# A three-stage decoder kernel on one core: the copy of V moved to the front of its attention step, the feed-forward's input rows split bank by bank, and a one-column sigmoid ahead of each pair

## The chip, the cores and the metric

The kernel runs on one core of one Trainium2 chip. The metric is the device time of one execution, in microseconds; lower is better. Engines are called by the names that the profile uses: PE (TensorE, matmuls), PEld (its weight loads), DVE (VectorE), ACT (ScalarE), POOL (GpSimd), SP (the queue that issues the transfers).

## The reference, cut to what matters

```python
# x: 16 batches x 256 rows x 512; everything in fp32
x = layernorm(x + attention(x))          # 16 heads of 128, causal softmax
x = layernorm(x + retention(x, ctx))     # cross stage, gated
x = layernorm(x + ffn(x))

def attention(x):                        # per batch and head
    q, k, v = x @ W_Q + b_Q, x @ W_K + b_K, x @ W_V + b_V
    z = softmax(mask(q @ k.T / sqrt(128))) @ v
    return sum_over_heads(z @ W_O) + b_O

def ffn(x):                              # weights quantised to -1, 0, 1
    x1, x2 = x @ ternary(w1).T, x @ ternary(w2).T      # 512 -> 1408
    return (sigmoid(x1) * x2) @ ternary(w3).T          # 1408 -> 512
```

## The kernel before, in words

Every engine has its own instruction stream, written out by hand, and semaphores tie the streams together. A wait for the n-th event of a semaphore is written `wait_ge(s, after(n))`. Each engine works its stream strictly in order, so an instruction that waits holds everything behind it on that engine. Matmul operands are split into a high and a low part (`_hi`, `_lo`), and a product is two or three matmuls. The high part is usually written by ACT (a copy with rounding out of PSUM), the low part by DVE (PSUM minus the high part).

**Attention.** Four groups of four heads, and within a group the 16 batches; a batch has four steps, `h` = 0 to 3, one head each. PE does in `attend(b)` for each step: the scores of step h, the queries of the next step (12 matmuls of 256 columns), `mix` of the step before (probabilities times V, five matmuls), the keys of the next step (12 of 256), then one larger piece (12 matmuls of 512: at h = 0 the second tile of V, `values(b, 1)`; at h = 1 and 2 the output projection of the batch before; at h = 3 the first tile of V of the next batch), and last three transposes of the probabilities. Before `mix(b, 0)`, which PE does in step h = 1, it waits for three things: the low part of the transposed probabilities (`s_ptlo`), both copies of V that DVE makes (`s_vlo`), and the low part of an earlier z (`s_zlo`).

V is made in two pieces in the same PSUM bank. ACT and DVE split the first piece at h = 0 (`v_hi`, `v_lo`). The second piece is for the diagonal block alone; DVE copies it whole (`v_all`, line 1128) in step h = 1. DVE's order in a step is: `pt_split` (pt_lo, line 1152), `row_max` (two reductions over the scores, line 1137), then at h = 0 and 1 `v_split`, at h = 2 and 3 `add_output` (line 1164), then `normalise`, the low part of the queries, of z, and of the keys.

**Feed-forward.** Eight pairs of batches, 512 rows each, and 11 chunks `f` of the hidden width. `up(p, f)` is 16 matmuls (line 814): for m = 0 and 1 (w1 and w2), for the four chunks c of the input width, with xt2_hi and with xt2_lo. ACT takes the sigmoid of one bank (`sig`, line 1081), DVE multiplies it by the other (`hid`, line 1481), ACT makes hid_hi (line 1084), DVE makes hid_lo (line 1256), and `down(p, f)` (line 827) is eight matmuls that add into four banks. PE does up(f) before down(f - 1). In the first pair DVE also makes the ternary weights of chunk f + 1 in chunk f (`ternary`, lines 1383 and 1386).

The input of the next pair is transposed by PE at the end of a pair: `rows_3(p + 1, 0)` ahead of down(p, 9), into banks 2 and 3, and `rows_3(p + 1, 1)` ahead of down(p, 10), into banks 0 and 1. ACT then makes xt2_hi, one instruction for two banks (line 968), and DVE makes xt2_lo, again one for two banks (line 1256; the page prints both tiles as xt_hi and xt_lo). Each half `j` of the pair has four chunks of 256 columns; bank a of its two holds the chunks 2a and 2a + 1. `up(p, 0)` and `up(p, 1)` begin with a wait for both halves. The bank of half 1 and chunk pair a is the bank that up(p, 0) writes for m = a.

ACT runs pairs 0 to 6 in a hardware loop, and pair 7 is written out behind it. The table load that a sigmoid needs is in no line of the kernel: the compiler puts it in.

Of the kernel before, what the change touches and what calls it, by code (L numbers as in the profile page):

```python
# [12 lines left out]
F32 = mybir.dt.float32  # L13
# [35 lines left out]
def after(events):  # L49


    return events + 1
# [67 lines left out]
def decoder_kernel(nc, t, out):  # L120
    with ExitStack() as ctx:
        def sb(name, shape, dt=F32, scope=ctx):
            return scope.enter_context(nc.sbuf_tensor(name, shape, dt))

        def sem(name):
            return ctx.enter_context(nc.semaphore(name))
# [100 lines left out]
        xt2_hi = sb("xt2_hi", [P, 2, CH, SEQ], F32R, ffn)  # L227
        xt2_lo = sb("xt2_lo", [P, 2, CH, SEQ], F32R, ffn)
        f_w = sb("f_w", [P, 3 * FC, 512], F32R, ffn)
        hid = sb("hid", [P, 2, 512], F32, ffn)  # L230
        hid_hi = sb("hid_hi", [P, 2, 512], F32R, ffn)
        hid_lo = sb("hid_lo", [P, 2, 512], F32R, ffn)
# [14 lines left out]
        def step_after(b, h):  # L247
# [22 lines left out]
        names = ("s_bo s_bn s_aggr s_var s_rdev s_mean s_xn s_xt s_xthi s_xtlo s_ctxhi s_ctxlo s_xq s_xqhi s_xqlo s_xs "  # L270
                 "s_g s_ghi s_glo s_whsplit s_wh s_araw s_ahi s_alo s_back s_xv s_xvhi s_xvlo s_xo s_gate s_relu "
                 "s_yc s_ys s_wy s_wyt s_wythi s_wytlo s_xout s_res s_gohi s_golo s_abs s_ones "
                 "s_tot s_totps s_thr s_neg s_fw s_up s_sig s_hid s_hhi s_hlo s_down s_y3 s_y3n s_yout").split()
        (s_bo, s_bn, s_aggr, s_var, s_rdev, s_mean, s_xn, s_xt, s_xthi, s_xtlo, s_ctxhi, s_ctxlo, s_xq, s_xqhi, s_xqlo, s_xs,
         s_g, s_ghi, s_glo, s_whsplit, s_wh, s_araw, s_ahi, s_alo, s_back, s_xv, s_xvhi, s_xvlo, s_xo, s_gate,
         s_relu, s_yc, s_ys, s_wy, s_wyt, s_wythi, s_wytlo, s_xout, s_res, s_gohi, s_golo, s_abs, s_ones,
         s_tot, s_totps, s_thr, s_neg, s_fw, s_up, s_sig, s_hid, s_hhi, s_hlo, s_down, s_y3, s_y3n,
         s_yout) = later = tuple(sem(n) for n in names)

        block = ctx.enter_context(nc.Block())  # L280

# [230 lines left out]
        def _(pe):  # L512
# [290 lines left out]
            def up(p, f, first):  # L803
                if first:
                    pe.wait_ge(s_fw, after(3 * f + 2))
                if f >= 2:
                    pe.wait_ge(s_hid, after(FC * p + f - 1))
                else:
                    pe.wait_ge(s_xtlo, after(2 * p + 2 * BATCH + 2))
                for m in range(2):  # L810
                    for c in range(CH):
                        w = f_w[:, 3 * f + m, c * P:(c + 1) * P]
                        for i, x in enumerate((xt2_hi, xt2_lo)):
                            mm = pe.matmul(bank[f % 2 * 2 + m].rearrange("p (j n) -> p j n", j=2), w, x[:, :, c, :],  # L814
                                           start=(c == 0 and i == 0), stop=(c == CH - 1 and i == 1),
                                           skip_group_check=True)
                mm.then_inc(s_up, 1)
# [39 lines left out]
        def _(act):  # L857
# [109 lines left out]
            def split_banks(hi, base, done):  # L967
                nc.scalar.copy(hi, psum[:, base:base + 2, :]).then_inc(done, 1)
# [52 lines left out]

            def xt2_split(p, j):
                act.wait_ge(s_xt, after(2 * p + 2 * BATCH + j + 1))
                split_banks(xt2_hi[:, j, :, :].rearrange("p (a c) n -> p a (c n)", a=2), 2 - 2 * j, s_xthi)

            def relu(p, k):
                act.wait_ge(s_gate, after(4 * p + k + 1))
# [60 lines left out]
                keep_rows(2 * BATCH + j, xn2, j, 0)  # L1088

            def pass_3(p, more):  # L1090
                for f in range(FC):
                    hidden(p, f)
                    if more and f in (6, 7):
                        keep_rows(2 * p + 2 * BATCH + 2 + f - 6, xn2, f - 6, p + 1)
                if more:
                    for j in range(2):
                        xt2_split(p + 1, j)
# [6 lines left out]
        def _(dve):  # L1104
# [104 lines left out]
            def attend(b):  # L1209
                for h in range(GH):  # L1210
                    later_step = not (b.start and b.first and h == 0)
                    more = not (b.end and h + 1 == GH)
                    stats_too = isinstance(b.hg, int) and b.hg == GROUPS - 1 and not b.first and not b.end
                    if later_step:
                        pt_split(*step_before(b, h))
                    row_max(b, h)
                    if h < TPB:
                        v_split(b, h)
                    elif b.end:
                        if h == GH - 1:  # L1220
                            add_output(b.prev(), 0)
                    elif not (b.start and b.first):
                        add_output(b.prev(), h - TPB)
                    normalise(b, h)
                    if more:
                        qk_lo(*step_after(b, h), 0)
                    if stats_too and h == GH - 1:
                        row_stats_1(b.prev(), 0)
                    if later_step:
                        z_split(*step_before(b, h))  # L1230
                    if more:
                        qk_lo(*step_after(b, h), 1)
                    if stats_too and h == GH - 1:
                        row_stats_1(b.prev(), 1)
                        keep_stats_1(b.prev())
                    for u in SPLIT_FIRST[h] if b.first else ():
                        split_w(b.hg, u)
                    for u in SPLIT_LAST[h] if b.last and not b.end else ():
                        split_w(b.hg + 1, u)
# [15 lines left out]
            def minus(out_ap, a, hi, done):  # L1255
                nc.vector.tensor_tensor(out=out_ap, in0=a, in1=hi.bitcast(F32), op=ALU.subtract).then_inc(done, 1)  # L1256
# [111 lines left out]
            def norm_3(p, j):  # L1368
# [8 lines left out]
                    dve.wait_ge(s_back, after(n + BATCH - 1))  # L1377
                normal_rows(1, TPB * n, xn2, j)

            def ternary(u):  # L1380
                m = u % 3
                dve.wait_ge(s_fdma[u % RING], (u // RING + 1) * 16)
                nc.vector.tensor_scalar(f_neg[:, u % 2, :], f_raw[:, u % RING, :], thr[:, 1, m:m + 1], None,
                                        ALU.is_lt).then_inc(s_neg, 1)
                dve.wait_ge(s_neg, after(u + 1))
                nc.vector.scalar_tensor_tensor(out=f_w[:, u, :], in0=f_raw[:, u % RING, :],
                                               scalar=thr[:, 0, m:m + 1], in1=f_neg[:, u % 2, :],
                                               op0=ALU.is_gt, op1=ALU.subtract).then_inc(s_fw, 1)
# [37 lines left out]
            def pass_2(p, more):  # L1426
                group_stats(p, 0)
                group_stats(p, 1)
                group_norm(p, 0)
                gated(p, 0)  # L1430
                group_norm(p, 1)
                if more:
                    xv_low(p + 1, 0, 0)
                    xv_low(p + 1, 0, 1)
                    norm_2(p + 1, 0)
                gated(p, 1)
                group_stats(p, 2)
                if more:
                    xt_low(2 * p + BATCH + 2, 0, 2, xt_hi, xt_lo)
                group_stats(p, 3)  # L1440
                group_norm(p, 2)
                if more:
                    xv_low(p + 1, 1, 0)
                    xv_low(p + 1, 1, 1)
                group_norm(p, 3)
                wyt_low(p, 0)
                gated(p, 2)
                if more:
                    norm_2(p + 1, 1)
                wyt_low(p, 1)  # L1450
                gated(p, 3)
                if not more:
                    norm_3(0, 0)
                residual(p, 0)
                wyt_low(p, 2)
                residual(p, 1)
                if not more:
                    norm_3(0, 1)
                wyt_low(p, 3)
                residual(p, 2)  # L1460
                if not more:
                    for u in range(2):
                        ternary(u)
                if more:
                    xt_low(2 * p + BATCH + 3, 1, 2, xt_hi, xt_lo)
                else:
                    xt_low(2 * BATCH, 0, 2, xt2_hi, xt2_lo)
                residual(p, 3)

            with dve.Fori(0, PAIRS - 1) as p:  # L1470
# [33 lines left out]
                    nc.vector.tensor_scalar(y3[:, i, :], y3[:, i, :], bn[:, i, 0:1], rdev[:, i, 0:1],  # L1504
                                            ALU.subtract, ALU.mult).then_inc(s_y3n, 1)

            xt_low(2 * BATCH + 1, 1, 0, xt2_hi, xt2_lo)
            ternary(2)

            def pass_3(p, first, more):  # L1510
                for f in range(FC):
                    if first and f + 1 < FC:
                        for m in range(3):
                            ternary(3 * (f + 1) + m)
                    hidden(p, f)
                    hidden_low(p, f)
                    if not first and f < 4:
                        (last_stats, last_rows)[f // 2](p - 1, f % 2 * 2)
                    if more and f in (4, 5):
                        norm_3(p + 1, f - 4)  # L1520
                if more:
                    for j in range(2):
                        xt_low(2 * p + 2 * BATCH + 2 + j, j, 2 - 2 * j, xt2_hi, xt2_lo)
                last_sums(p)

            dve.wait_ge(s_rdev, after(S2))
# [69 lines left out]
```

## Time and profile before

| | us |
|---|---|
| median of 3 runs | 2834.83 (2834.72 to 2836.89) |
| the profiled execution | 2837.33 |
| its span, first to last instruction | 2835.2 |
| PE busy | 2737.5 |
| DVE busy | 1545.4 |
| ACT busy | 1213.4 |
| POOL busy | 395.6 |

The span is cut into three stages: attention ends near 1890 us, the cross stage near 2310 us, the feed-forward near 2825 us. In a row of the timeline the first number is the start in us from the start of the span, the second the duration in us. Matmuls overlap, so a matmul's duration is not what it adds to the time: the distance between starts is.

### The profile page before, as it was taken

What the parts mean: (1) busy time and instruction counts of PE and PEld (TensorE: products, weight loads), DVE (VectorE), ACT (ScalarE), POOL (GpSimd) and SP (SyncE); (2) the same over time, 40 slices, a digit from 0 to 9 for tenths busy, and PEclk for the clock granted to TensorE, in tenths of its full rate; (3) what the DMA queues carried; (4) which work ended last, traced back from release to release, by engine and by line L of the source; (5) the groups of instructions that cost most, each with busy time, mean ns of one, the idle gap of its engine ahead of it and who ended that gap; (6) DMA issues with size and microseconds to landing.
All of it is one profiled execution on the core that took longest, in us unless ns stands there. A gap on an engine that the chain in (4) does not pass through costs nothing.

```text
span 2835.2 us, 51056 instructions
## 1 busy us (share of the span) xinstructions
PE 2737.5 (97%) x17266; PEld 2445.7 (86%) x17266; DVE 1545.4 (55%) x4206; ACT 1213.4 (43%) x3742; POOL 395.6 (14%) x282
## 2 busy tenths in 40 slices
PE   8999999999999999999999999989899989999998
PEld 7999998899999899999999999979788877888876
DVE  5444446544444644444555555556688876444344
ACT  5444445444444544444554444435333322232231
POOL 3112120101101010110101010015312200000000
PEclk9999999999999999999999999999899999999999
DMA  4111111000001100000110000013100012000000
GB/s 149 34 50 33 45 46 64 30 19 28 19 28 33 65 29 19 28 19 29 55 41 28 19 28 19 11 64 119 45 22 30 30 52 71 15 15 15 15 15 30
DMA packets 45433, 106.57 MB, mean 38 GB/s; under 512 B 5168, under 2 KB 13616, under 8 KB 45104
## 3 DMA queue, kind: packets, MB, share of 16 engines
q1 hardware_dynamic: 45360, 105.62, 11.3%
q8 instruction: 43, 0.70, 0.1%
q14 instruction: 30, 0.25, 0.0%
HBM read 97.21 MB, written 8.39 MB: 37 GB/s over the span
## 4 chain that ended last, share of the span: by engine, by line
PE 71%; issue 20%; DVE 6%; ACT 2%; POOL 1%; DMA 0%; DVEq 0%; POOLq 0%; ACTq 0%
PE psum L516 21%; PE psum L517 21%; PE psum L518 21%; PE psum L561 3%; PE psum L572 2%; PE psum L552 2%; DVE psum L1137 1%; DVE v_all L1128 1%; PE psum L623 1%; ACT pt_hi L900 1%; DVE y_raw L1403 1%; PE psum L728 1%; DVE y_raw L1397 0%; DVE negmax L1137 0%; DVE xn L1275 0%
## 5 line engine op out<-in xcount | busy, mean ns | idle before, releaser
L516 PE MATMUL psum<-x_hi,w_hi 128*128 128x256 f32 x2048 | 600.8, 293 | 8.5 <-DVE w_lo L1107 8.5
L517 PE MATMUL psum<-x_lo,w_hi 128*128 128x256 f32 x2048 | 580.1, 283 | 1.3 <-issue 1.3
L518 PE MATMUL psum<-x_hi,w_lo 128*128 128x256 f32 x2048 | 581.0, 284 | 0.0
L516 PEld LDWEIGHTS psum<-x_hi,w_hi 128*128 128x128 f32 x2048 | 392.3, 192 | 8.5 <-POOLq L403 8.5
L517 PEld LDWEIGHTS psum<-x_lo,w_hi 128*128 128x128 f32 x2048 | 392.6, 192 | 1.7 <-issue 1.7
L1152 DVE TENSOR_TENSOR pt_lo<-psum,pt_hi 128x256 fp32r<-128x256 f32 x256 | 108.7, 424 | 519.2 <-ACT pt_hi L900 519.2
L518 PEld LDWEIGHTS psum<-x_hi,w_lo 128*128 128x128 f32 x2048 | 391.5, 191 | 0.0
L814 PE MATMUL psum<-xt_hi,f_w 128*128 128x512 f32 x704 | 277.4, 394 | 7.9 <-DVE xt_lo L1256 6.2
L412 POOL CAST x_hi<-x_raw 128x1024 fp32r<-128x1024 f32 x63 | 65.6, 1041 | 1544.8 <-PE psum L518 1537.1
L899 ACT COPY pt_all<-psum 128x128 f32<-128x128 f32 x256 | 68.4, 267 | 496.0 <-PE psum L561 495.9
L814 PE MATMUL psum<-xt_lo,f_w 128*128 128x512 f32 x704 | 275.7, 392 | 0.0
L1111 DVE SCALAR_TENSOR_TENSOR k_lo<-psum,bias_all,k_hi 128x256 fp32r<-128x256 f32 x256 | 123.9, 484 | 236.2 <-ACT k_hi L878 236.2
L890 ACT ACTIVATE probs<-psum,negmax 128x128 f32<-128x128 f32 x256 | 94.1, 368 | 266.4 <-DVE negmax L1137 266.4
L516 PE MATMUL psum<-w_hi,z_hi 128*128 128x512 f32 x512 | 201.9, 394 | 2.3 <-DVE z_lo L1111 1.1
L517 PE MATMUL psum<-w_lo,z_hi 128*128 128x512 f32 x512 | 201.3, 393 | 0.0
L516 PE MATMUL psum<-w_hi,x_hi 128*128 128x512 f32 x512 | 201.1, 393 | 0.0
L517 PE MATMUL psum<-w_lo,x_hi 128*128 128x512 f32 x512 | 201.0, 393 | 0.0
L518 PE MATMUL psum<-w_hi,z_lo 128*128 128x512 f32 x512 | 200.8, 392 | 0.0
L518 PE MATMUL psum<-w_hi,x_lo 128*128 128x512 f32 x512 | 200.3, 391 | 0.0
L876 ACT ACTIVATE k_all<-psum,bias_all 128x128 f32<-128x128 f32 x256 | 94.4, 369 | 185.8 <-PE psum L518 185.7
L1137 DVE CUSTOM_DVE_ANT_0 psum<-psum,mask 128x128 f32<-128x128 f32 (+1 forms) x512 | 171.9, 378 | 0.9 <-PE psum L518 0.9
L1481 DVE TENSOR_TENSOR hid<-psum,sig 128x512 f32<-128x512 f32 x88 | 60.8, 691 | 200.6 <-ACT sig L1081 200.6
(167 smaller groups left out, 6644.9 us busy)
## 6 DMA issues: line engine op xcount, KB each, us to landing
x_raw<-in_xT SPq DMA_DIRECT2D x64, 512.0 KB, 3.5
w_raw<-in_w_attn SPq DMA_DIRECT2D x64, 256.0 KB, 2.8
ctx_raw<-in_ctxT SPq DMA_DIRECT2D x32, 512.0 KB, 3.3
w_abs<-in_w_abs SPq DMA_DIRECT2D x64, 132.0 KB, 2.1
f_raw<-in_w_ffn SPq DMA_DIRECT2D x33, 256.0 KB, 2.8
acc<-in_x SPq DMA_DIRECT2D x16, 512.0 KB, 4.8
out<-y SPq DMA_DIRECT2D x32, 256.0 KB, 2.1
wgo_raw<-in_w_gate SPq DMA_DIRECT2D x1, 1024.0 KB, 4.8
```

Source lines behind the costliest of these rows:

```text
L412: nc.gpsimd.tensor_copy(hi, x_raw[:, b.slot, :]).then_inc(s_xhi, 1)
L516: pe.matmul(out_ap, lh, rh, start=first, stop=False, skip_group_check=True)
L517: pe.matmul(out_ap, lh, rl, start=False, stop=False, skip_group_check=True)
L518: return pe.matmul(out_ap, ll, rh, start=False, stop=last, skip_group_check=True)
L561: mm = pe.transpose(ps_pt[:, i * P:(i + 1) * P], probs[:, i * P:(i + 1) * P], ident[:, :])
L814: mm = pe.matmul(bank[f % 2 * 2 + m].rearrange("p (j n) -> p j n", j=2), w, x[:, :, c, :], start=(c == 0 and i == 0), stop=(c == CH - 1 an ...
L876: nc.scalar.activation(all_ap[:, :], (ps_k if part else ps_q)[:, 0:P], ACT.Identity, bias=bias_of(b, part, h))
L890: nc.scalar.activation(probs[:, 0:P], ps_s[:, 0:P], ACT.Exp, bias=negmax[:, 0:1], scale=-1.0, accum_out=rowsum[:, 0:1])
L899: nc.scalar.copy(pt_all[:, :], ps_pt[:, SEQ:KEYS])
L1111: nc.vector.scalar_tensor_tensor(out=out_ap, in0=ps, scalar=bias_ap, in1=hi_ap.bitcast(F32), op0=ALU.add, op1=ALU.subtract).then_inc(done, 1)
L1137: nc.vector.tensor_tensor_reduce(s, s, mask[:, SEQ - (qt + 1) * P:SEQ], -SCALE, 3e38, ALU.add, ALU.min, negmax[:, qt:qt + 1]).then_inc(s_m ...
L1152: nc.vector.tensor_tensor(out=pt_lo[:, :], in0=ps_pt[:, 0:SEQ], in1=pt_hi[:, :].bitcast(F32), op=ALU.subtract).then_inc(s_ptlo, 1)
```

## The change

Three edits.

- Attention, DVE: the copy `v_all` comes first in step h = 1, ahead of `pt_split` and `row_max`. Its wait, for the last matmul of values(b, 1), moves with it.
- Feed-forward, all eight pairs: xt2_hi and xt2_lo are each made by two instructions of one bank (512 columns) in place of one of two banks (1024). Each has its own event on two new semaphores, `s_x2hi` and `s_x2lo`. PE no longer waits for everything at the start of up(p, 0) and up(p, 1): it waits before chunk 0 of up(p, 0) for bank 0 of the second half, and before chunk 2 for bank 1. The first half is covered by these, since DVE works in order.
- Feed-forward, ACT: each pair begins with a sigmoid of one column of a constant into a tile `primer` that nothing reads. It waits for nothing.

```diff
+        primer = sb("primer", [P, 1], F32, ffn)
...
 def up(p, f, first):
                 if f >= 2:
                     pe.wait_ge(s_hid, after(FC * p + f - 1))
-                else:
-                    pe.wait_ge(s_xtlo, after(2 * p + 2 * BATCH + 2))
                 for m in range(2):
                     for c in range(CH):
+                        if f == 0 and m == 0 and c % 2 == 0:
+                            pe.wait_ge(s_x2lo, after(4 * p + 2 + c // 2 + 1))
...
             def xt2_split(p, j):
                 act.wait_ge(s_xt, after(2 * p + 2 * BATCH + j + 1))
-                split_banks(xt2_hi[:, j, :, :].rearrange("p (a c) n -> p a (c n)", a=2), 2 - 2 * j, s_xthi)
+                for a in range(2):
+                    nc.scalar.copy(xt2_hi[:, j, 2 * a:2 * a + 2, :].rearrange("p c n -> p (c n)"), bank[2 - 2 * j + a]
+                                   ).then_inc(s_x2hi, 1)
...
             def pass_3(p, more):
+                nc.scalar.activation(primer[:, :], ident[:, 0:1], ACT.Sigmoid)
                 for f in range(FC):
                     hidden(p, f)
...
+                    if h == 1:
+                        v_split(b, 1)
                     if later_step:
                         pt_split(*step_before(b, h))
                     row_max(b, h)
-                    if h < TPB:
-                        v_split(b, h)
+                    if h == 0:
+                        v_split(b, 0)
+                    elif h == 1:
+                        pass
                     elif b.end:
...
+            def xt2_low(p, j):
+                for a in range(2):
+                    dve.wait_ge(s_x2hi, after(4 * p + 2 * j + a + 1))
+                    minus(xt2_lo[:, j, 2 * a:2 * a + 2, :].rearrange("p c n -> p (c n)"), bank[2 - 2 * j + a],
+                          xt2_hi[:, j, 2 * a:2 * a + 2, :].rearrange("p c n -> p (c n)"), s_x2lo)
...
                 else:
-                    xt_low(2 * BATCH, 0, 2, xt2_hi, xt2_lo)
+                    xt2_low(0, 0)
...
-            xt_low(2 * BATCH + 1, 1, 0, xt2_hi, xt2_lo)
+            xt2_low(0, 1)
...
                     for j in range(2):
-                        xt_low(2 * p + 2 * BATCH + 2 + j, j, 2 - 2 * j, xt2_hi, xt2_lo)
+                        xt2_low(p + 1, j)
```

## Rows read from the trace of the kernel before

**Rows 1.** The waits of PE: us in total, times, longest.

```profile
PE psum L516 <- DVE v_all L1128: 21.3, 62, 0.3
...
PE psum L814 <- DVE xt_lo L1256: 6.2, 8, 2.5
...
PE psum L827 <- DVE hid_lo L1256: 5.1, 7, 1.0
...
PE psum L814 <- DVE f_w L1386: 1.7, 3, 0.7
```

**Rows 2.** The timeline of PE over two attention steps: start, duration, [idle before].

```profile
1009.10 0.39 PE L552 MATMUL psum<-k_all,q_all 128*128 128x128 f32 x2
...
1016.22 0.39 PE L552 MATMUL psum<-k_all,q_all 128*128 128x128 f32 x2
...
1018.74 0.38 PE L516 MATMUL psum<-pt_hi,v_hi 128*128 128x256 f32 x1 [0.34 <-DVE v_all L1128]
...
1023.92 0.39 PE L552 MATMUL psum<-k_all,q_all 128*128 128x128 f32 x2
```

**Rows 3.** The timeline around one copy of V: PE, ACT and DVE.

```profile
1015.65 0.40 PE L518 MATMUL psum<-w_hi,x_lo 128*128 128x512 f32 x1
...
1016.58 0.38 ACT L900 CAST pt_hi<-psum 128x256 fp32r<-128x256 f32 x1
...
1016.99 0.42 DVE L1152 TENSOR_TENSOR pt_lo<-psum,pt_hi 128x256 fp32r<-128x256 f32 x1 [2.34 <-ACT pt_hi L900]
...
1017.92 0.69 DVE L1128 COPY v_all<-psum 128x512 f32<-128x512 f32 x1
```

**Rows 4.** The timeline at step h = 1 of the last batch.

```profile
1862.04 0.35 PE L516 MATMUL psum<-pt_hi,v_hi 128*128 128x256 f32 x1 [0.32 <-issue]
```

**Rows 5.** The timeline from one feed-forward pair to the next.

```profile
2379.60 1.02 ACT L968 CAST xt_hi<-psum 128x1024 fp32r<-128x1024 f32 x1 [0.70 <-PE psum L623]
...
2380.65 1.23 DVE L1256 TENSOR_TENSOR xt_lo<-psum,xt_hi 128x1024 fp32r<-128x1024 f32 x1 [0.49 <-ACT xt_hi L968]
...
2381.00 0.39 PE L827 MATMUL psum<-f_w,hid_lo 128*128 128x512 f32 x1
2381.79 2.48 DVE L1493 TENSOR_TENSOR y<-psum,acc 128x512 f32<-128x512 f32 x4
2381.93 0.50 PE L814 MATMUL psum<-xt_hi,f_w 128*128 128x512 f32 x1 [0.54 <-DVE xt_lo L1256]
2382.27 0.39 PE L814 MATMUL psum<-xt_lo,f_w 128*128 128x512 f32 x1
```

**Rows 6.** Groups of ACT, 2100 to 2835 us: busy, mean ns.

```profile
L1035 ACT CAST wyt_hi<-psum 128x512 fp32r<-128x512 f32 x24 | 14.1, 586 | 40.6 <-PE psum L728 40.6
```

**Rows 7.** The sigmoid's line: duration min/median/max in ns, first and last start.

```profile
L1081 ACT ACT_TABLE_LOAD  x7: 1283/1283/1283, 2319.5 to 2703.2; - x7
```

**Rows 8.** The timeline of a pair's front: its table load and its first down.

```profile
2385.96 1.28 ACT L1081 ACT_TABLE_LOAD   x1 [5.34 <-PE psum L814]
...
2389.10 0.39 PE L814 MATMUL psum<-xt_lo,f_w 128*128 128x512 f32 x1
...
2390.18 0.49 PE L827 MATMUL psum<-f_w,hid_hi 128*128 128x512 f32 x1 [0.69 <-DVE hid_lo L1256]
```

**Rows 9.** The timeline in the last pair: PE's first up and first down.

```profile
2762.63 0.50 PE L814 MATMUL psum<-xt_hi,f_w 128*128 128x512 f32 x1 [0.54 <-DVE xt_lo L1256]
...
2770.02 0.39 PE L827 MATMUL psum<-f_w,hid_hi 128*128 128x512 f32 x1
```

**Rows 10.** The timeline of the first pair: first up, and DVE's hid of f = 0 and 4.

```profile
2312.77 0.77 PE L814 MATMUL psum<-xt_hi,f_w 128*128 128x512 f32 x1 [2.45 <-DVE xt_lo L1256]
...
2321.43 0.69 DVE L1481 TENSOR_TENSOR hid<-psum,sig 128x512 f32<-128x512 f32 x1 [4.07 <-ACT sig L1081]
...
2343.59 0.69 DVE L1481 TENSOR_TENSOR hid<-psum,sig 128x512 f32<-128x512 f32 x1
```

**Rows 11.** Busy time of a stretch: engines, then PEclk, DMA share, GB/s.

```profile
2311.70:2318.40 6.70, 5.63 (x13) 4.46 (x14) 5.51 (x9) 0.61 (x1) 0.00 (x0) 0.51 0.34 111
```

More of the change, by code:

```diff
@@ L272, in decoder_kernel @@
                  "s_yc s_ys s_wy s_wyt s_wythi s_wytlo s_xout s_res s_gohi s_golo s_abs s_ones "
-                 "s_tot s_totps s_thr s_neg s_fw s_up s_sig s_hid s_hhi s_hlo s_down s_y3 s_y3n s_yout").split()
+                 "s_tot s_totps s_thr s_neg s_fw s_up s_sig s_hid s_hhi s_hlo s_down s_y3 s_y3n s_yout s_x2hi s_x2lo").split()
         (s_bo, s_bn, s_aggr, s_var, s_rdev, s_mean, s_xn, s_xt, s_xthi, s_xtlo, s_ctxhi, s_ctxlo, s_xq, s_xqhi, s_xqlo, s_xs,
@@ L277, in decoder_kernel @@
          s_tot, s_totps, s_thr, s_neg, s_fw, s_up, s_sig, s_hid, s_hhi, s_hlo, s_down, s_y3, s_y3n,
-         s_yout) = later = tuple(sem(n) for n in names)
+         s_yout, s_x2hi, s_x2lo) = later = tuple(sem(n) for n in names)
         block = ctx.enter_context(nc.Block())
```

## The prediction

> **What bounds the kernel now.** I read the busy times first (the table above): PE is at work 2737.5 of 2835.2 us, 97%, DVE, the next, 55%. So the time is PE's work plus the moments in which PE waits, and what matters is which of these waits the edits reach. The second view is therefore PE's list of waits [rows 1]. Three of its lines belong to the edited places: DVE's copy v_all, 62 waits; xt_lo at the head of `up`, 8; hid_lo ahead of `down`, 7. The list counts only idle time; a matmul's tail overlaps its successor, and the first matmul after a pause is spaced wider. So the third view is the timeline of PE, and I price each wait there by distances between starts.
>
> All sums are against the profiled execution (2837.33 us, span 2835.2). The median is 2834.83, so the saving is taken off that.
>
> **Edit 1, v_all to the step's front.** PE's work is the same in each of the four steps of a batch. The step h = 0 goes from 1009.10 to 1016.22, 7.12 us; the step h = 1 from 1016.22 to 1023.92, 7.70 us, and holds the pause that v_all ends [rows 2]. I read the step distance at all 62 waits: nine give 7.70, the others 7.71 or 7.72. The wait costs 7.71 - 7.12 = 0.59 us, not the 0.34 that is listed as idle. In batch 63 the same instruction waits 0.32 us [rows 4]; the profile calls it "issue", but it is the same place and length, and I count it as a 63rd case.
>
> Why does PE wait? `mix(b, 0)` needs pt_lo and v_all. pt_lo is done at 1016.99 + 0.42 = 1017.41. v_all comes last, from 1017.92 to 1018.61, because row_max stands before it; PE goes on at 1018.74 [rows 2, 3]. The copy's own input is there much earlier: the last matmul of values(b, 1) starts at 1015.65 and lasts 0.40, to 1016.05 [rows 3].
>
> Moved to the front, v_all can start near 1016.10 and ends near 1016.79. pt_lo can't start before 1016.96, when ACT's pt_hi ends (1016.58 + 0.38), and started at 1016.99 [rows 3]. So the copy fills DVE's wait for ACT, which is listed as 2.34 us idle, with about 0.2 us to spare, and pt_lo and row_max stay where they are. What is queued behind the new wait on DVE is pt_lo and then row_max. PE takes mix(b, 0) up at 1018.74 - 0.59 = 1018.15 at the earliest, so pt_lo may slip by 0.7 us before anything is lost. After the edit step h = 1 has less DVE work behind the scores than h = 2, which has an add_output of the same size there and no PE wait. I therefore take the whole wait away: 62 x 0.59 + 0.59 = **37.2 us**. Batch 0 lies in the start-up, where weights arrive late: between nothing and 0.6 us; I take nothing.
>
> **Edit 2, rows split by bank.** The wait at the front of a pair: the last matmul of down starts at 2381.00, the first of up at 2381.93, the next at 2382.27 [rows 5]. The spacing without a wait is (2389.10 - 2382.27) / 30 = 0.228 us [rows 5, 8]. So 0.93 - 0.23 = 0.70, and 0.34 - 0.23 = 0.11 for the restart: 0.81 us, in pairs 1 to 7. The list agrees: 6.2 = 2.45 + 7 x 0.54.
>
> Now in halves. ACT starts at 2379.60. A copy of one bank takes 0.59 by its nearest row [rows 6], so bank 0 is there at 2380.19. DVE was free from 2380.16 (2380.65 less 0.49 idle) [rows 5]. Its half takes 0.69 like v_all [rows 3]: 2380.22 to 2380.91, and PE may go on near 2380.96 (today 0.05 after DVE's end). PE is ready at 2381.00 + 0.23 = 2381.23. Margin 0.27 us; the wait goes. Chunk 2 is needed four matmuls later, at 2382.14; bank 1 is done on DVE near 2381.53 (four such operations in a row took 2.48, so 0.62 apart) [rows 5]. The two waits now stand inside `up`, already met. I take 7 x 0.81 = **5.7 us**; the bounds are 0 and 5.7.
>
> A split pays the start of an operation twice. By the rows, two halves on DVE end 0.62 + 0.69 = 1.31 after the start against 1.23: 0.08 more, 16 times, under PE's work except once in the first pair. The Trainium skill ("VectorE: DVE Perf Modes", section on the TRN2 errata) speaks against splitting: each instruction pays a fixed cost that a larger one pays once. By its formula for fp32 two halves cost 0.16 us more than the whole, which is an estimate; DVE would be free 0.1 us later in each pair, and the wait would still go. The 0.69 us of the trace agrees with that formula.
>
> **Edit 3, the primer.** The compiler has put a table load of 1.283 us ahead of the sigmoid, seven times for eight pairs: once in each pass of ACT's loop [rows 7]. It runs after the wait for up(p, 0), at 2385.96, so the first sigmoid of the pair, and hid_lo behind it, come 1.28 us late, and the first down waits [rows 8]. The last pair, which has no load, is the comparison without it: from the first up to the first down 2770.02 - 2762.63 = 7.39 us [rows 9], against 2390.18 - 2381.93 = 8.25 [rows 5, 8]. With 0.11 for the restart that is 0.97 us. With the primer ahead, the load goes where the primer is: behind the last xt2_hi, near 2380.85, to 2382.15, then a sigmoid of one column, between nothing and 0.59 us. ACT's next work comes at 2385.96, so 3 us are spare and it costs nothing. Pairs 1 to 6: 6 x 0.97 = **5.8 us**. The seventh load is in the first pair.
>
> **The first pair.** Here PE waits 2.45 us at the front [rows 10]. DVE was idle for xt_hi, so the first half of xt2_lo is done 1.02 - 0.59 = 0.43 earlier through ACT and 1.23 - 0.69 = 0.54 through DVE [rows 5, 6]: `up` starts 0.97 earlier. Less the 0.08 of the other half, which stands ahead of DVE's last residual of the cross stage: 0.9. The load takes 1.28 out of the way to hid(0). From there DVE sets the pace in this pair: its hid go from 2321.43 to 2343.59 in four chunks, 5.54 us each [rows 10], while 24 matmuls take 5.47, and PE has three waits for f_w [rows 1]. DVE's start, hid(0), moves by 0.9 + 1.28 = **2.2 us**, and PE follows it. Bounds 0.9 and 2.2, if the clock is as before.
>
> **Sum.** 37.2 + 5.7 + 5.8 + 2.2 = 50.9. Span 2784.3, median 2834.83 - 50.9 = **2783.9 us**, 1.8% less.
>
> **The rivals.**
>
> *The split does not clear the wait, or the load does not move.* For: the margin at the pair's front is only 0.27 us, made up of a copy and two hand-overs that this trace does not show in this place. Against: the rows above. If the wait stays whole, 5.7 us are missing: 2789.6. If the load stays at the first real sigmoid, 5.8 + 1.3 are missing: 2791. Together 2796.
>
> *The clock.* At the first pair's front PE waits 2.45 us [rows 10], and over 2311.70 to 2318.40 the granted clock is 0.51 [rows 11], so the lower level, 1.2 GHz. 13 matmuls stand there, 5.63 / 13 = 0.433 us each, so 13 x (0.433 - 0.228) = 2.7 us are the clock's. If the shorter pause leaves the clock up, 2.7 more are saved: 2781.2. It can also fall in another place of the stage changes, which moves the time the other way by as much: 2786.6. The Trainium skill ("TensorE: Matmul & The Clock Gate", Part 1) says that the monitor runs free of the kernel, so that the same pause may cost or not. The three times of before, 2.2 us apart, fit that.
>
> *Another wait takes v_all's place.* PE meets the scores' operands, pt_lo and z_lo in the same step. If v_all ahead of pt_lo made mix(b, 0) wait for pt_lo as long, attention would keep its 37.2 us: 2821. The condition is a pt_lo that is 1.3 us late (0.7 spare + 0.59). Against: the copy's input is complete 0.94 us before pt_lo starts [rows 3].
>
> *Slower.* The same mechanism further on: DVE stands in the new wait until values(b, 1) is finished, and the step cannot go on without pt_lo. Each batch then loses pt_lo's delay less 0.7 us. It is slower than before by over 0.2% once that is above 0.59 + (13.7 + 5.7) / 63 = 0.90, a delay of 1.6 us; with 2 us the time is 2834.8 + 63 x (1.3 - 0.59) - 13.7 = 2866. The wait would have to end at 1017.9, and nothing in the trace holds values(b, 1) that long.
>
> **How the numbers follow.** 0.2% (5.7 us) is about what a measurement of this kernel can tell from no change. All edits as written: 0.73. One of edits 2 and 3 without its gain, or only part of it: 0.16. Both: 0.03. The clock is spread over all of these. More saved than the sum, from the start-up and the clock together: 0.05. v_all's wait replaced, no measurable change beyond the 13.7 us of the feed-forward: 0.02, half of it within 0.2%. Slower: 0.01. The range for 8 in 10 reaches down by the clock (2.7), batch 0 (0.6) and the distance of before's runs from each other (2.2), to 2778.4, and up to the case of one edit lost (2789.6 or 2791), to 2790.5. Faster 0.98, same 0.01, slower 0.01.
>
> **What would show each step.** PE's list of waits without v_all, all steps at 7.12, batches 28.5 us apart instead of 29.1; v_all starting 0.05 after values(b, 1) and ending ahead of pt_lo. No xt_lo wait at pairs 1 to 7, and matmuls 0.228 apart across the two new waits. Seven table loads, each right behind the last xt2_hi, and no hid_lo wait but the last of 0.98. Pairs (2762.63 - 2381.93) / 6 - 0.81 - 0.97 = 61.7 us apart [rows 5, 9]. The forecast is wrong if pt_lo or z_lo appear in PE's list in v_all's place, if the load stands behind the primer's place, or if the clock falls in a stretch where it was full.

## The result and the profile after

The changed kernel takes 2786.53 us (median of four runs, 2784.2 to 2787.67), against 2835.74 us for the kernel before, timed beside it: the ratio is 0.9825, with a 95% interval of 0.9808 to 0.9842. That is faster by 49.2 us. The forecast was 50.9 us less and 2783.9 us, with a range of 2778.4 to 2790.5. The time lies in the range, and its sign and size are as forecast. The profiled execution spans 2785.2 us, 50.0 less than before.

PE's list of waits in the changed kernel (us in total, times, longest), for the lines that stood there before:

```profile
PE psum L815 <- DVE xt_lo L1264: 1.5, 1, 1.5
PE psum L815 <- DVE f_w L1400: 1.3, 2, 0.7
...
PE psum L828 <- DVE hid_lo L1264: 0.9, 1, 0.9
```

These answer to [rows 1]. v_all is gone, xt_lo is down from eight waits to the one of the first pair, hid_lo from seven to the one of the last chunk.

The timeline around one copy of V, to be read beside [rows 3]:

```profile
993.50 0.40 PE L519 MATMUL psum<-w_hi,x_lo 128*128 128x512 f32 x1
...
993.94 0.69 DVE L1132 COPY v_all<-psum 128x512 f32<-128x512 f32 x1 [1.44 <-PE psum L519]
994.07 0.39 PE L553 MATMUL psum<-k_all,q_all 128*128 128x128 f32 x2
...
994.84 0.42 DVE L1156 TENSOR_TENSOR pt_lo<-psum,pt_hi 128x256 fp32r<-128x256 f32 x1 [0.21 <-ACT pt_hi L901]
...
996.08 0.28 PE L517 MATMUL psum<-pt_hi,v_hi 128*128 128x256 f32 x1
```

The copy starts 0.04 after the last matmul of values(b, 1) ends, is done 0.21 before pt_lo can start, and PE goes into mix(b, 0) without a pause: the matmul ahead of it starts at 995.96. The forecast had 0.05 and 0.2.

The timeline from one feed-forward pair to the next, beside [rows 5, 8]:

```profile
2337.16 1.08 ACT L1026 CAST xt_hi<-psum 128x512 fp32r<-128x512 f32 x2 [0.66 <-PE psum L624]
...
2337.78 1.29 DVE L1264 TENSOR_TENSOR xt_lo<-psum,xt_hi 128x512 fp32r<-128x512 f32 x2 [0.33 <-ACT xt_hi L1026]
...
2338.26 1.28 ACT L1094 ACT_TABLE_LOAD   x1
2338.60 0.40 PE L828 MATMUL psum<-f_w,hid_lo 128*128 128x512 f32 x1
2338.83 0.39 PE L815 MATMUL psum<-xt_hi,f_w 128*128 128x512 f32 x1
2339.06 0.39 PE L815 MATMUL psum<-xt_lo,f_w 128*128 128x512 f32 x1
...
2339.55 0.20 ACT L1094 ACTIVATE primer<-ident 128x1 f32<-128x1 f32 x1
```

PE passes from down to up at its usual spacing. The table load runs right behind the last xt2_hi, and the one-column sigmoid takes 0.20. Both edits do what they say.

**Where the 50.0 us of the span come from.** I cut both timelines of PE at the same matmuls: the scores of batch 0's step h = 2; those of batch 63's step h = 2; the transposes rows_3(0, 0); the first up of pair 1; the end. Below are their starts in us, then what each stretch is shorter by.

```
                          before     after     shorter by
batch 0, step 2            32.80     30.44       2.36
batch 63, step 2         1865.68   1825.94      37.38
rows_3(0, 0)             2303.20   2263.36       0.10
first up of pair 1       2381.93   2338.83       3.26
end of the span          2835.2    2785.2        6.90
```

Attention was forecast at 37.2 and gave 37.4. The first pair with the front of pair 1 was forecast at 2.2 + 0.81 = 3.0 and gave 3.3. Pairs 1 to 7 were forecast at 6 x (0.81 + 0.97) = 10.7 and gave 6.9. Almost 4 us are missing there, and the start-up gave 2.4 where the forecast took nothing. So the sum is better than its parts.

The missing part is the same in every pair. Pairs were 63.45 us apart and should be 61.67; they are 62.25 apart (2338.83, 2401.05, 2463.30, and so on). From the first up to the first down it is 7.28, as forecast. The rest lies in down, in every chunk: from the first of eight downs to the next matmul behind them it is 1.86 us, against 1.81 before. The matmuls themselves are longer. The group of down with hid_hi in the changed kernel (min/median/max in ns):

```profile
L828 PE MATMUL psum<-f_w,hid_hi x352: 392/396/498, 2281.7 to 2773.5; 128*128 128x512 f32 x176
```

and in the kernel before:

```profile
L827 PE MATMUL psum<-f_w,hid_hi x352: 389/389/504, 2323.6 to 2823.4; 128*128 128x512 f32 x176
```

With hid_lo the median is 395 against 389. These are the same matmuls, on the same data, at the full clock: it is 1.00 over 2300 to 2770 us in the changed kernel, and over 2330 to 2825 us before. Nothing in the forecast accounts for 7 ns more in each. Two theories: the new tile `primer`, declared ahead of hid, hid_hi and hid_lo, has moved down's operands in memory (A); or ACT and DVE now work at other moments relative to PE (B).

### The profile page after: what moved, and what is told of

Same layout as the page of the kernel before. It is cut to its first block, busy times and chain, and to the rows that moved or that the text cites. A ratio compares the mean times of both kernels' runs of the same rounds, so it can differ in the third digit from the quotient of the medians.

```text
span 2785.2 us, 51122 instructions
## 1 busy us (share of the span) xinstructions
PE 2719.4 (98%) x17266; PEld 2440.8 (88%) x17266; DVE 1552.5 (56%) x4222; ACT 1208.6 (43%) x3766; POOL 395.9 (14%) x282
## 4 chain that ended last, share of the span: by engine, by line
PE 76%; issue 19%; DVE 3%; ACT 1%; POOL 1%; DMA 0%; DVEq 0%; SPq 0%; POOLq 0%; ACTq 0%
PE psum L517 22%; PE psum L518 22%; PE psum L519 22%; PE psum L562 3%; PE psum L553 2%; PE psum L573 2%; PE psum L624 1%; DVE y_raw L1417 1%; PE psum L729 1%; DVE y_raw L1411 0%; DMA w_raw<-in_w_attn 0%; DVE xn L1283 0%; DVE xv_lo L1264 0%; POOL rdev L464 0%; DVE bn_raw L1175 0%
```

## The experiments

The kernel before was timed beside each of them. Its median was 2837.33 beside e1 to e4, 2835.15 beside e5, e6 and e8, 2834.92 beside e7 and e9, and 2834.47 beside e10. "Pairs" is the distance between first ups in pairs 1 to 7. Where a kernel is said to be e1 with or without something, the tile `primer` lies behind all others in it, as in e1.

**e1_tile_last: the tile behind all others.**

```diff
-        primer = sb("primer", [P, 1], F32, ffn)
         hid = sb("hid", [P, 2, 512], F32, ffn)
...
         y3 = sb("y3", [P, 4, DIM], F32, ffn)
+        primer = sb("primer", [P, 1], F32, ffn)
```

> The changed kernel with the one-column tile allocated behind all other feed-forward tiles instead of ahead of hid, hid_hi, hid_lo and y3, so that these lie where they lay before the change. The instructions are the same. Theory A (placement: the tile shifts the operands of down, and its matmuls start 0.2325 us apart instead of 0.2275): the median duration of a down matmul returns from 396 to 389 ns, eight downs take 1.82 us instead of 1.86, pairs are 61.7 us apart instead of 62.25, and the time falls by 4 to 5 us, to about 2782. Theory B (the other phase of ACT's and DVE's work against PE, which the change brings, makes the matmuls slower): nothing changes, 62.25 and 2786.5.

Measured: 2782.5 us (2780.53 to 2785.06; ratio 0.9814, 0.9801 to 0.9828), span 2778.7, pairs 61.64. Down in this kernel:

```profile
L828 PE MATMUL psum<-f_w,hid_hi x352: 387/389/499, 2279.4 to 2767.0; 128*128 128x512 f32 x176
```

Theory A's numbers, all of them. 61.64 is also what the forecast's sum for a pair gives (61.67).

**e2_tile_only: the kernel before, with the unused tile.**

```diff
         f_w = sb("f_w", [P, 3 * FC, 512], F32R, ffn)
+        primer = sb("primer", [P, 1], F32, ffn)
```

> The kernel before with an unused tile of one column allocated in the place that the change gives it, and nothing else. Theory A (placement): down matmuls 396 ns instead of 389, pairs 64.0 us apart instead of 63.45, the time 4 to 5 us longer, about 2840. Theory B (phase): nothing changes, 63.45 and 2835.7.

Measured: 2839.89 us, ratio 1.0014 (1.0005 to 1.0023), pairs 63.97 instead of 63.45. The median of down is 396 ns with hid_hi and 395 with hid_lo. A declaration that no instruction uses costs 2.6 us by the medians (the interval of the ratio allows 1.4 to 6.5), and 0.52 us in each pair by the trace. Theory B is out: here ACT and DVE do what they did before.

**e3_v_only: the V copy's move alone, in the kernel before** (the hunk of `attend` in the change).

> The kernel before with the V copy's move alone. If the sum over the edits holds, attention gives all of its part: no v_all wait, every step 7.12 us, 37.4 us from batch 1 on and 2.4 us in the start-up, so about 2796, with pairs 63.45 us apart as before. Rival: the three edits lean on each other (the clock, the first pair) and the part of attention is under 37 or over 42 us.

Measured: 2796.63 us, ratio 0.9864 (0.9849 to 0.9879), no v_all wait, steps of 7.11 and 7.12. From batch 0's step h = 2 (30.33) to batch 63's (1824.56) it takes 1794.2 us, against 1832.9 before: 38.7. The edits add up: this one gives 40.7 us, and from here to e1, which has all three and the tile out of the way, it is another 14.1, for the 13.7 that the forecast gave the feed-forward.

**e4_no_primer: e1 without the one-column sigmoid.**

```diff
-                nc.scalar.activation(primer[:, :], ident[:, 0:1], ACT.Sigmoid)
```

> The kernel of e1 less the one-column sigmoid (the tile stays, behind all others). The table load goes back to the first real sigmoid: first up to first down 8.25 us instead of 7.28 in pairs 1 to 6, a hid_lo wait of 0.69 in each, pairs 62.65 us apart, 5.8 us plus 1.3 for the first pair more than e1. Rival: with the rows ready earlier the load no longer delays the first down, and the time is that of e1.

Measured: 2789.36 us, 6.9 more than e1; pairs 62.63, 0.99 more; first up to first down 8.10 instead of 7.25. Its list of waits has hid_lo as before the change:

```profile
PE psum L828 <- DVE hid_lo L1263: 5.1, 7, 1.0
```

The price of the table load was read rightly: 0.97 per pair forecast, 0.99 measured. The split alone does not hide the load.

**e5_one_wait: e1 with one wait for all pieces.**

```diff
+                elif f == 0:
+                    pe.wait_ge(s_x2lo, after(4 * p + 4))
                 for m in range(2):
                     for c in range(CH):
-                        if f == 0 and m == 0 and c % 2 == 0:
-                            pe.wait_ge(s_x2lo, after(4 * p + 2 + c // 2 + 1))
```

> The kernel of e1 with PE waiting for all four pieces of xt2_lo ahead of chunk 0, in place of a wait per chunk pair; the split by bank stays. In the changed kernel's trace DVE ends the last piece at 2339.07, and PE starts the pair's first up at 2338.83. If the waits per chunk matter, PE waits about 0.3 us in pairs 1 to 7 and pays 0.1 for the restart: 7 x 0.4 = 2.8 us, about 2785.3, pairs 62.05 us apart. Rival: the split alone has cleared the wait, and the time is that of e1, 2782.5, pairs 61.64.

Measured: 2784.71 us against e1's 2782.5 (ratios 0.9827 and 0.9814, intervals that overlap), span 2782.4 against 2778.7. The trace decides: pairs are 62.11 apart, 0.47 more than in e1, where 0.4 was expected. The timeline of PE and DVE in this kernel:

```profile
2397.96 1.29 DVE L1264 TENSOR_TENSOR xt_lo<-psum,xt_hi 128x512 fp32r<-128x512 f32 x2 [0.30 <-ACT xt_hi L1026]
...
2398.75 0.39 PE L828 MATMUL psum<-f_w,hid_lo 128*128 128x512 f32 x1
2399.31 0.50 PE L815 MATMUL psum<-xt_hi,f_w 128*128 128x512 f32 x1 [0.17 <-DVE xt_lo L1264]
```

PE stands until DVE's second half ends at 2399.25. So of the 0.81 us at a pair's front, the split by bank brings 0.34 and the wait per chunk 0.47. The idle column shows 0.17 for it. From start to start it is 0.56 instead of 0.23, and the matmul after that comes 0.33 later instead of 0.23; together 0.43.

**e6_one_more and e6_two_more: more DVE work at the step's front.**

```diff
+                    for i in range(2):
+                        nc.vector.tensor_reduce(spare[:, i:i + 1], ps_v[:, :], AX_X, ALU.add)
                     nc.vector.tensor_copy(v_all[:, b.slot, :], ps_v[:, :]).then_inc(s_vlo, 1)
```

This is e1 with two more; e6_one_more has `range(1)`.

> The kernel of e1 with one more DVE operation on V's bank ahead of v_all in step h = 1 (a sum over 512 columns into a spare column; extra work). It takes about 0.62 to 0.69 us, so pt_lo starts about 0.45 later and ends near the equivalent of 1017.87, before PE's 1018.15: if the spare of 0.7 us that the prediction gives is right, nothing is lost, 2782.5, steps of 7.12. Rival: the front of the step is already tight, and each of the 63 steps gets 0.4 us longer: 2808.

> As e6_one_more with two more operations: pt_lo ends near the equivalent of 1018.5, 0.35 us after PE is there. With the spare of 0.7 us the step h = 1 takes about 7.5 to 7.6 us, 63 x 0.45 = 28 us more than e1, about 2810, and PE's list of waits has pt_lo in it some 62 times. Rival: the spare is larger than 1.2 us, and nothing is lost.

Measured: 2782.99 us with one, which is e1's time, and steps of 7.12; 2808.09 us with two (ratio 0.9906, 0.989 to 0.9923), steps h = 1 of 7.51, so 0.39 longer, and 63 x 0.39 = 24.6 of the 25.6 us. In the timeline of the kernel with two:

```profile
1009.39 1.29 DVE L1134 TENSOR_REDUCE spare<-psum 128x1 f32<-128x512 f32 x2 [1.44 <-PE psum L520]
...
1010.60 0.68 DVE L1135 COPY v_all<-psum 128x512 f32<-128x512 f32 x1
1011.20 0.41 DVE L1159 TENSOR_TENSOR pt_lo<-psum,pt_hi 128x256 fp32r<-128x256 f32 x1
...
1011.42 0.28 PE L520 MATMUL psum<-x_hi,w_lo 128*128 128x256 f32 x1
1011.84 0.38 PE L518 MATMUL psum<-pt_hi,v_hi 128*128 128x256 f32 x1
```

The scores of this step start at 1009.52. pt_lo starts 1.68 after them, against 0.77 in the changed kernel (994.84 less 994.07), so it is 0.91 late. Mix starts 0.42 after its predecessor instead of 0.12, so 0.30 late. The spare is 0.91 - 0.30 = 0.6 us; 0.7 was forecast. And the rival in which pt_lo takes v_all's place is a real mechanism, which sets in close to where it was put. The kernel is on the good side of it. One expectation missed: I expected pt_lo 62 times in PE's list, and it is there three times, as in e1, since a pause this short is covered by the tail of the matmul before. Only the distance between starts shows it.

**e8_only_hid_shifted: the tile behind hid_hi and hid_lo, ahead of hid and y3.**

```diff
+        hid_hi = sb("hid_hi", [P, 2, 512], F32R, ffn)
+        hid_lo = sb("hid_lo", [P, 2, 512], F32R, ffn)
         primer = sb("primer", [P, 1], F32, ffn)
         hid = sb("hid", [P, 2, 512], F32, ffn)
-        hid_hi = sb("hid_hi", [P, 2, 512], F32R, ffn)
-        hid_lo = sb("hid_lo", [P, 2, 512], F32R, ffn)
```

> The changed kernel with the one-column tile allocated behind hid_hi and hid_lo and ahead of hid and y3. If what slows the down matmuls is the place of their own weights operands (hid_hi, hid_lo), the pairs are 61.64 us apart and down matmuls take 389 ns as in e1, 2782.5. Rival: the shifted tiles that DVE and ACT read and write beside PE (hid, y3) slow PE, pairs 62.25, 396 ns, 2786.5.

Measured: 2781.91 us, pairs 61.64, down 389 ns. The tiles that ACT and DVE alone use don't matter; the matmul operands do. (The edit does one thing more: `hid`, 4096 bytes, no longer lies between f_w and hid_hi.)

**e7_tile_64B and e7_tile_32B: the changed kernel with a wider tile.**

```diff
-        primer = sb("primer", [P, 1], F32, ffn)
+        primer = sb("primer", [P, 16], F32, ffn)
...
-                nc.scalar.activation(primer[:, :], ident[:, 0:1], ACT.Sigmoid)
+                nc.scalar.activation(primer[:, 0:1], ident[:, 0:1], ACT.Sigmoid)
```

The kernel with 32 bytes has `[P, 8]`.

> The changed kernel with the primer tile in its place and 16 columns wide (64 bytes) instead of 1 (4 bytes); the sigmoid still writes one column. If the slower down comes from where hid_hi and hid_lo begin within a unit of 64 bytes or less, pairs are 61.64 us apart, down matmuls take 389 ns and the time is that of e1, 2782.5. Rival: any tile between f_w and hid costs, 62.25, 396 ns, 2786.5.

> As e7_tile_64B with 8 columns (32 bytes). Pairs 61.64 us apart if the unit is 32 bytes or less, 62.25 if it is 64.

Measured: 2789.21 us and 2788.31, pairs 62.43 and 62.25, down 398 and 396 ns with hid_hi. The expectation of the 64 bytes failed: that shift is the worst of all, so it isn't where hid_hi and hid_lo begin within 64 bytes. 4 and 32 bytes give the same 62.25, which would fit an allocator that rounds a tile up; the addresses of the tiles were not read, here or in any of these runs.

**e10_all_shifted: the tile ahead of all feed-forward tiles.**

```diff
+        primer = sb("primer", [P, 1], F32, ffn)
         f_raw = sb("f_raw", [P, RING, 512], F32, ffn)
```

> The changed kernel with the one-column tile allocated ahead of all feed-forward tiles, so that f_w, xt2_hi, xt2_lo, hid_hi and hid_lo are all moved by the same amount and keep their distances. If the slower down comes from the distance of its two operands (f_w and hid_hi or hid_lo), pairs are 61.64 us apart and down matmuls take 389 ns, 2782.5. Rival: it comes from where the weights operands begin by themselves; then down stays at 396 ns, and up, whose weights f_w are moved too, gets longer as well: 62.25 or more, 2786.5 or more.

Measured: 2781.95 us, ratio 0.9816 (0.98 to 0.9833), pairs 61.65, down 389 ns, up 7.25 from first up to first down as in e1. All operands are shifted, and nothing is lost, though hid_hi and hid_lo have the same tiles ahead of them as in the changed kernel. So it is not their place by itself, but their place relative to f_w, the other operand of down (f_w moves, hid_hi and hid_lo are the weights), or to a tile ahead of f_w, which down doesn't read. Interference from the writes of ACT and DVE does not fit: in the changed kernel none of the 704 down matmuls takes less than 392 ns, while DVE is busy 56% and ACT 43% of the time, and 618 of the 704 take 390 ns or less before. The distance between down's two operands is what is left. Why it costs time, no run shows.

**e9_wtot_last: the same idea in the cross stage.**

```diff
-        wtot = sb("wtot", [P, 3], F32, cross_1)
...
         g_lo = sb("g_lo", [P, XH, DH], F32R, cross_1)
+        wtot = sb("wtot", [P, 3], F32, cross_1)
```

> The kernel of e1 with a tile of the cross stage (wtot, three columns, 12 bytes) allocated behind the tiles of its first pass instead of ahead of them, so that the matmul operands xq_hi, xq_lo, g_hi, g_lo move by 12 bytes. If a shifted operand costs in that pass what hid_hi and hid_lo cost in down, 16 batches of 36 matmuls get 3 to 7 ns shorter each: 2 to 4 us, about 2779 to 2780, and the first pass is that much shorter. Rival: these matmuls don't feel it, and the time is that of e1, 2782.5.

Measured: 2783.43 us (2780.55 to 2785.11), no gain on e1. In the first cross pass the batches follow each other at 5.03 us (1876.61, 1881.65, 1886.68), against 5.01 in e1 (1873.20, 1878.22, 1883.23): 0.02 longer, the wrong way. The matmuls of xq_hi and xq_lo with ctx_hi and ctx_lo, whose operands have moved against each other, take the same mean durations as in e1 (322, 280 and 279 ns at 256 columns). A small tile ahead of operands is not bad as such, and here two operands were moved against each other without a difference.

## Why the forecast came out as it did

**Edit 1** was right in each step: the price of the wait (0.59 a batch, read from step distances and not from the 0.34 of idle time), the 63rd case, the place of the copy and its margins. 37.2 forecast, 37.4 measured. That these agree to 0.2 says little by itself: the same stretch takes 1794.2 us in e3 and 1796.2 in e7_tile_32B, whose attention is the same. The 62 steps at 7.12 in place of 7.71 are the firmer evidence. One size was a little off, the spare of pt_lo: 0.7 us forecast, 0.6 by e6.

**Edit 3** was right: 0.97 a pair forecast, 0.99 by e4, and the last pair without a load was a fair comparison.

**Edit 2** was right in its mechanism: 0.81 a pair, which no run has by itself, and which is seen in the sum. In e1, where the tile is out of the way, pairs are 1.81 us closer than before, for 1.78 forecast (0.81 + 0.97). By the rows, a split should have cost DVE 0.08 each time: 1.29 for two halves against 1.23 for the whole is 0.06. The estimate from the Trainium skill ("VectorE: DVE Perf Modes", section on the TRN2 errata) was 0.16; the trace is nearer to the rows, since the halves overlap (1.29 us for two of 0.69).

**The term that was missing** is the memory that the primer tile takes. The forecast prices its instruction, rightly at nothing, and never asks what its declaration moves. It costs 62.25 - 61.64 = 0.61 us a pair, about 4 us in the whole (2786.5 against 2782.5). From the first up of pair 1 to the end, e1 takes 442.2 us and the changed kernel 446.4. So it is all of the 3.8 us that pairs 1 to 7 lack. That the total still came within 1.7 us of the forecast is luck: the start-up below gave 2.4 that the sum had at nothing.

**The first pair** gave 2.45 us for 2.2, and the agreement is in part luck. DVE sets the pace in it, as forecast: counted from the start of rows_3(0, 0), hid(0) comes 2.60 earlier (after 15.63 us instead of 18.23), and so does hid(4). But hid(0) did not get there by the forecast's sum, 0.9 for the first up and 1.28 for the load. The transposes rows_3(0, 1) run before the first up, and in the changed kernel they fell into the stretch of low clock:

```profile
2269.45 1.97 PE L624 MATMUL psum<-ident,xn 128*128 128x128 f32 x8 [2.25 <-DVE acc L1436]
2272.91 0.77 PE L815 MATMUL psum<-xt_hi,f_w 128*128 128x512 f32 x1 [1.49 <-DVE xt_lo L1264]
```

They take 1.97 instead of 1.09, and that 0.88 eats what the split gains: the wait is down from 2.45 to 1.49, but the first up comes 9.55 after rows_3(0, 0), against 9.57 before. In e4 the clock is 1.00 over these transposes:

```profile
2270.71 1.09 PE L624 MATMUL psum<-ident,xn 128*128 128x128 f32 x8 [2.26 <-DVE acc L1435]
2273.29 0.77 PE L815 MATMUL psum<-xt_hi,f_w 128*128 128x512 f32 x1 [1.49 <-DVE xt_lo L1263]
```

Its first up comes 8.68 after rows_3(0, 0) (2264.61), so 0.89 earlier than before: the forecast's 0.9 was right where the clock left it alone. In return fewer matmuls of up stood in the low stretch of the changed kernel: from the first up to hid(0) it is 6.07 instead of 8.66. The load's share of that is 1.17 by e4 against e1 (7.48 and 6.31), for 1.28 forecast; the other 1.4 or so are the clock's. The busy times of that stretch in the changed kernel (PEclk is the third number from the end):

```profile
2269.40:2277.00 7.60, 6.05 (x20) 4.88 (x21) 5.90 (x13) 3.50 (x5) 0.54 (x1) 0.56 0.23 64
```

0.56, so again the lower level, 1.2 GHz, for the most part, as in [rows 11], but earlier in the work. This is one of the things by which the forecast said that it would be wrong: the clock fell in a stretch where it was full. It cost nothing in sum here: the transposes lost 0.88, and the first ups gained about 1.4.

**The start-up** was the unknown with the wrong bound: 0 to 0.6 us, and it gave 2.4. mix(0, 0) starts 1.05 earlier (27.81 to 26.76), and from there to the step h = 2 it takes 3.68 us instead of 4.98. The second part, 1.3 us, is the clock's. Over 28 to 33 us the kernel before had 0.66, and the changed one has its full clock over 26 to 31. The third row is e2, in which DVE's order is that of the kernel before:

```profile
28.00:33.00 5.00, 4.14 (x21) 3.84 (x21) 1.94 (x6) 2.62 (x14) 0.00 (x0) 0.66 0.88 274
```

```profile
26.00:31.00 5.00, 3.38 (x24) 2.94 (x25) 3.21 (x12) 3.61 (x17) 0.00 (x0) 1.00 0.80 263
```

```profile
28.00:33.00 5.00, 3.93 (x33) 3.69 (x33) 2.98 (x11) 2.83 (x13) 0.00 (x0) 1.00 0.89 285
```

With the full clock, e2 takes 3.64 us from mix(0, 0) (27.62) to the step h = 2 (31.26), like the changed kernel. In e4, which has the change's attention, the clock was 0.72 over 27 to 33 us, and it takes 5.17 (27.34 to 32.51). So this part goes with the clock and not with the edit. The first part is not safe to own either: in the kernels with the change's attention and no operation added to it, mix(0, 0) starts anywhere from 26.57 (e1) to 27.56 (e9), against 27.81 and 27.62 with the old order. The part that goes with the clock is the forecast's rival of the clock. That the same pause may or may not cost fits what the Trainium skill says ("TensorE: Matmul & The Clock Gate", Part 1), that the monitor does not run in step with the kernel.

What is left open: which distances between two matmul operands are good, and why e9 shows no price. Tiles of 4, 32 and 64 bytes were tried in one place, and taking out the 4096 of `hid` (e8) is free. Larger shifts, and the same sweep in attention, were not tried. The fastest versions are e1, e8 and e10 (2782.5, 2781.9, 2782.0), one line away from the change.

## What to carry to other kernels

Price a wait by distances between starts against a twin without the wait (another step, the last pair): the idle column showed 0.34 for 0.59, 0.69 for 0.97, and nothing for 0.39. Put a copy whose input is ready early into the gap in which its engine waits for someone else, and give a table load the idle time of its engine. And count what a new tile moves, not only what it does. Here the cure was to declare the small tile behind the matmul operands; elsewhere (e9) its place made no difference. So compare the median duration of an untouched matmul group before and after, in which a shift shows at once.

## What the runs showed of the hardware

In this kernel a matmul of 128 x 512 takes 389 ns or 396 to 398, and starts 0.227 or 0.233 us after the one before (1.81 and 1.86 us for eight), depending on where its two operands in SBUF lie relative to each other. The same instructions were slow with hid_hi and hid_lo moved by a tile of 4, 32 or 64 bytes against f_w (396, 396, 398 ns), and fast when everything moved together or the tile lay behind them (389). I had not expected a price for that at all; over 704 such matmuls it is some 4 us. It is no general rule: in the first cross pass (e9) such a shift changed no duration of the matmuls of xq with ctx.

The granted clock fell again in the start-up (over 26 to 33 us) in the kernel before and in e4, and in no other of these kernels, and cost 1.3 to 1.5 us there (4.98 and 5.17 against 3.64 to 3.68), whatever DVE's order.
